# Gated sums of six of eight token groups turned by VectorE in 32x32 blocks, with x and the result moved in the same block order

### What does this kernel compute?

```python
x = L0_attn_z
xn = _layernorm(x, axis=-1)
s = _L0_attn_ref(xn, ln_w, ln_b, W_qkv, b_qkv, W_proj, b_proj)   # xn + proj(attention(layernorm(xn)))
g = _silu(_L0_ffn_ref(xn, W1, b1, W2, b2, Wr, br))
x = x + s * g
```

### What does the change do?

For the groups 0 to 5 TensorE's transposes are gone. VectorE turns each 32x32 block of the gated sum in place of them (`dve.transpose` on 128x512 into ffn, which is free by then), and adds half of it to x_out. A block turned in place leaves feature block `a` of a token on partitions 32a to 32a+31, so x is loaded into x_out, and the result stored from it, in that order: one transfer for each group and feature block, with 32 contiguous features (128 bytes) for each token. There are 24 loads of that kind, issued one in every four blocks from block 40 on, and 24 stores. Groups 6 and 7 stay as they were.

```diff
+TILE = 32
+    x_tiles = x.rearrange("b (g c i) d -> (b g) i c d", i=TILE, c=TG // TILE)
+    out_tiles = out.rearrange("b (g c i) d -> (b g) i c d", i=TILE, c=TG // TILE)
@@ SyncE
-            for g in range(NG):
+            for g in range(BESIDE, NG):
                 sp.dma_start(x_out[:, g, :, :], x_g[g]).then_inc(S("tx"), 16)
+            def tile_rows(g, a):
+                return x_out[a * TILE:(a + 1) * TILE, g, :, :].rearrange("p t d -> p (t d)")\
+                    .rearrange("p (c d) -> p c d", d=TILE)
+            def sp_x_tiles(g, a):
+                sp.dma_start(tile_rows(g, a), x_tiles[g][:, :, a * TILE:(a + 1) * TILE]).then_inc(S("tx"), 16)
+            x_at = {40 + 4 * k: k for k in range(BESIDE * P // TILE)}
             for n in range(BLOCKS):
...
+                if n in x_at:
+                    sp_x_tiles(x_at[n] * TILE // P, x_at[n] % (P // TILE))
             for g in range(NG):
                 wait(sp, "ty", 0, 0, g + 1)
-                sp.dma_start(out_g[g], x_out[:, g, :, :]).then_inc(S("out"), 16)
-            sp.wait_ge(S("out"), 16 * NG)
+                if g < BESIDE:
+                    for a in range(P // TILE):
+                        sp.dma_start(out_tiles[g][:, :, a * TILE:(a + 1) * TILE], tile_rows(g, a))\
+                            .then_inc(S("out"), 16)
+                else:
+                    sp.dma_start(out_g[g], x_out[:, g, :, :]).then_inc(S("out"), 16)
+            sp.wait_ge(S("out"), 16 * (NG - BESIDE + BESIDE * P // TILE))
@@ TensorE
-                ends.setdefault(4 * g + 2, []).append(lambda g=g: y_turn(g))
@@ VectorE
+            def turn_finish(g):
+                if g == 0:
+                    wait(dve, "tx", 0, 0, 16 * (NG - BESIDE + BESIDE * P // TILE))
+                wait(dve, "yg", 0, 0, g + 1)
+                dve.transpose(ffn[:, g, :], y[:, g, :]).then_inc(S("yt"), 1)
+                wait(dve, "yt", 0, 0, g + 1)
+                dst = x_out[:, g, :, :].rearrange("p t d -> p (t d)")
+                dve.scalar_tensor_tensor(dst, ffn[:, g, :], 0.5, dst, ALU.mult, ALU.add).then_inc(S("ty"), 1)
             def finish(g):
-                if g == 0:
-                    wait(dve, "tx", 0, 0, 16 * NG)
-                wait(dve, "tt", 0, 0, g + 1)
+                wait(dve, "tt", 0, 0, g - BESIDE + 1)
...
-                ends.setdefault(4 * g + 2, []).append(lambda g=g: finish(g))
+                ends.setdefault(4 * g + 2, []).append(lambda g=g: turn_finish(g))
```

### Where does the old version spend its time?

The page is one execution under the profiler, slowest core; times in us unless marked ns, Lnnn a source line. Parts: engine busy times, 40 slices in busy tenths (PEclk is TensorE's granted clock), DMA queues, the critical chain, the costliest instruction groups (busy, mean ns, idle before and its releaser), DMA issues.

```text
span 1029.5 us, 17024 instructions
## 1 busy us (share of the span) xinstructions
PE 1008.1 (98%) x5837; PEld 443.0 (43%) x5869; DVE 842.9 (82%) x1283; ACT 859.4 (83%) x1166; POOL 351.1 (34%) x432
## 2 busy tenths in 40 slices
PE   6999999999999999999999999999999999999998
PEld 4676666666666666667222222222222222222222
DVE  5757878878887887785799999999999999999953
ACT  7877667676767767666999999999999999999985
POOL 5795665656575565746200010001000001000010
PEclk9999999999999999999999999999999999999999
DMA  6542322315132231412421222122221222212113
GB/s 198 131 117 60 103 56 59 102 32 145 31 93 69 57 118 33 113 39 69 116 53 50 55 60 57 42 60 54 54 63 43 58 53 53 59 51 57 26 26 88
DMA packets 102955, 72.11 MB, mean 70 GB/s; under 512 B 25737, under 2 KB 87878, under 8 KB 102870
## 3 DMA queue, kind: packets, MB, share of 16 engines
q1 hardware_dynamic: 102870, 71.04, 26.5%
HBM read 53.12 MB, written 15.59 MB: 67 GB/s over the span
## 4 chain that ended last, share of the span: by engine, by line
PE 87%; DVE 5%; issue 2%; ACT 2%; POOL 0%; another core or an unknown queue 0%; DVEq 0%; ACTq 0%; POOLq 0%
PE psum L1044 22%; PE psum L1004 13%; PE psum L989 10%; PE psum L974 6%; PE psum L934 5%; PE psum L936 5%; PE psum L935 5%; PE psum L952 5%; PE psum L960 4%; PE psum L957 4%; PE psum L958 4%; DVE neg_max_half L1321 1%; DVE neg_max_half L1295 1%; DVE neg_max_half L1291 1%; ACT p_ring L855 1%
## 5 line engine op out<-in xcount | busy, mean ns | idle before, releaser
L855 ACT ACTIVATE p_ring<-psum 128x1024 f32<-128x1024 f32 x512 | 494.5, 1031 | 19.6 <-PE psum L1004 9.1
L1291 DVE TENSOR_REDUCE neg_max_half<-psum 128x2 f32<-128x1024 f32 x240 | 294.3, 1226 | 42.3 <-PE psum L989 34.2
L1044 PE MATMUL psum<-p_ring,v_sb 128*9 128x512 f32 x2048 | 267.6, 594 | 0.2 <-ACT o_sb L846 0.2
L1321 DVE TENSOR_REDUCE neg_max_half<-psum 128x1 f32<-128x512 f32 x304 | 200.0, 685 | 74.9 <-PE psum L974 60.2
L812 ACT ACTIVATE h_hi<-psum,cols 128x512 fp32r<-128x512 f32 x192 | 132.4, 690 | 114.8 <-PE psum L936 114.0
L670 POOL TENSOR_TENSOR h_lo<-h_split,h_hi 128x512 fp32r<-128x512 f32 x128 | 166.2, 1300 | 151.8 <-ACT h_split L815 151.4
L1004 PE MATMUL psum<-q_stack,k_stack 51*128 51x512 bf16 x1024 | 201.2, 385 | 1.3 <-ACT p_ring L855 0.7
L989 PE MATMUL psum<-k_max_stack,q_max_stack 48*128 48x512 bf16 x720 | 182.2, 378 | 1.1
L1004 PEld LDWEIGHTS psum<-q_stack,k_stack 51*128 51x128 bf16 x1024 | 49.1, 92 | 296.6 <-ACT p_ring L855 282.7
L1295 DVE TENSOR_REDUCE neg_max_half<-psum 128x1 f32<-128x512 f32 x240 | 161.2, 672 | 0.0
L624 POOL CAST neg_max_parts<-neg_max_rest 128x16 bf16<-128x16 f32 x32 | 6.5, 203 | 448.4 <-DVE neg_max_rest L1304 448.2
(11 more groups left out here) (121 smaller groups left out, 967.9 us busy)
## 6 DMA issues: line engine op xcount, KB each, us to landing
expert_w_bc<-expert_w_dram SPq DMA_DIRECT2D x64, 256.0 KB, 4.9
k_rows_dram<-qk_parts SPq DMA_DIRECT2D x24, 256.0 KB, 2.8
q_max_stack<-q_rows_dram SPq DMA_DIRECT2D x64, 96.0 KB, 2.5
k_max_stack<-k_rows_dram SPq DMA_DIRECT2D x64, 96.0 KB, 2.5
q_stack<-q_rows_dram SPq DMA_DIRECT2D x64, 96.0 KB, 2.5
k_stack<-k_rows_dram SPq DMA_DIRECT2D x64, 96.0 KB, 2.5
q_rows_dram<-qk_parts SPq DMA_DIRECT2D x8, 384.0 KB, 2.6
xz<-in_L_attn_z_dram SPq DMA_DIRECT2D x8, 256.0 KB, 4.9
```

The costliest lines, as they stand in the source:

```text
L855: act.activation(p_sb[:, n % PR, a, :, :].rearrange("p h t -> p (h t)"), scores_at(s), ACT.Exp, scale=SCALE).then_inc(S("P"), 1)
L1044: i = pe.matmul(o_bank[at:at + VR, :], v_sb[:, b * KT + kt, 2 * (p % PB) + hh, :], p_sb[:, n % PR, a, hh, :], start=(kt == 0), stop=(kt == ...
L1291: dve.tensor_reduce(flat[:, at[0]:at[1] + 1:at[1] - at[0]], psum[:, 5 * TG:7 * TG].rearrange("p (u t) -> p u t", u=2), AX.X, ALU.max, nega ...
L1321: dve.tensor_reduce(mx[:, p % MXR, c, hh * NT + t:hh * NT + t + 1], early_bank[m % 2], AX.X, ALU.max, negate=True).then_inc(S("R"), 1)
```

### What were the times without the change?

| | us |
|---|---|
| time, median of 3 runs | 1032.16 (1031.27 to 1032.86) |
| the profiled execution's own time | 1031.52 |
| its span | 1029.5 |
| PE busy | 1008.1 (98%) |
| ACT busy | 859.4 (83%) |
| DVE busy | 842.9 (82%) |
| POOL busy | 351.1 (34%) |
| DMA queue q1, share of 16 engines' span | 26.5% |
| blocks with groups beside them | about 984.5 to 1017.5 |

### What was expected?

TensorE was taken to bound the stage where groups are finished beside the attention, before and after the change. The sum was 1032.2 - 4.0 (transposes) + 0.4 (ScalarE) = 1028.6 us, range 1027.4 to 1035.0.

### What happened to the run time?

The edit hardly moved the run time (-0.45%).

| | before | after |
|---|---|---|
| time, median of 6 (lowest to highest), us | 1032.49 (1031.27 to 1034.68) | 1027.59 (1027.56 to 1029.22) |
| the profiled execution's own time, us | 1031.52 | 1027.56 |
| span, us | 1029.5 | 1025.8 |
| PE busy, us | 1008.1 | 1003.9 |
| DVE busy, us | 842.9 | 847.3 |

The ratio is 0.9955, 95% interval 0.9942 to 0.9968: faster by 0.45%. The medians differ by 4.9 us, the lowest executions and the two traced spans by 3.7 us. The traces account for those 3.7 us; the rest of the 4.9 is spread between executions, mostly of the kernel before.

A forecast was written before the change was run, and what follows sets the result against it.

The forecast's parts named there:

- 6 x 0.66 = 4.0 us: Groups finished beside the attention: TensorE stays the bound, so nearly all the transposes' time, 4.0 us, comes back.
- 0.4 for ScalarE: Blocks beside the attention: about 0.4 us taken off the gain, because ScalarE now has only 0.2 us of slack.
- Two blocks: Attention with groups finished beside it: TensorE's time per two blocks falls from 4.98 to 4.32 us, above ScalarE's 4.1.
- The tail behind the blocks: After the last attention block: the tail is unchanged.
- The turn: VectorE beside the attention: one 128x512 turn, estimated 0.7 us; with three other passes under 3 us of 4.3, off the path.
- The rival: Final stores: 128-byte packets take 29 ns, stores need 22 us, end near 1038 us; slower by over 0.2% had chance 0.23.
- break-even at 22 ns: Final stores: the change breaks even if a 128-byte packet takes about 22 ns.
- The step that missed: Stores after the blocks: 768 packets per engine at 13 ns take 10 us, done near 1020, before group 6's store about 1022.

### Why was the prediction right?

The change was forecast to save 3.6 us (1028.6 us, range 1027.4 to 1035.0). It took 1027.59 us, and the traced spans differ by 3.7 us (1029.5 to 1025.8). That the time came 1.0 us under the forecast lies in the number it started from: the forecast took 3.6 us off a median of 1032.16 us, while the fastest execution of the kernel before took 1031.27 us, and four of the six executions after the change lie within 0.05 us of 3.7 us below that.

- **Main cause.** TensorE bounded the last 13 blocks of attention, where six token groups are finished beside it, and its four transposes of 128x128 took 0.66 us of that bound for each group. Without them, that stretch fell from 32.99 to 29.38 us. Shown from both sides. With the transposes put back beside everything else of the change, and their result unread, the stretch took 32.99 us again and the kernel 1031.38 us, ratio to before 0.9999 (0.9990 to 1.0008). With the transposes taken out of the kernel before and all transfers left alone (VectorE then finishes the six groups from SBUF, and they are stored unturned), the stretch took 29.38 us and the kernel 1027.81 us. What replaced the transposes, six turns on VectorE, 24 loads and 24 stores, cost nothing on the path.
- **Size.** The forecast was nearly all of 6 x 0.66 = 4.0 us, less 0.4 for ScalarE; the stretch gave 3.61 us. Both terms were too small, by about 0.4 us each, and cancelled: that the sum came so close is in part luck. Two blocks were forecast at 4.32 us and took 4.25, 0.73 us less than before and not 0.66, since the score matmuls on either side of the gap now run as one piece (0.54 us for four in place of twice 0.32), against which those ahead of the next projection take 0.38 us in place of 0.32. Six times 0.73 would be 4.4 us. ScalarE took back 0.75 us of it: 0.28 us where it copies a head pair's result (two blocks of 4.53 us), and 0.47 us at the end. From the sixth projection to the first matmul behind the blocks there were 8.11 us before and 7.85 after, so the sixth group gave only 0.26 us; its chain now runs through two of ScalarE's exponentials (1.95 us). The other five gave 3.35 us together: 24.88 us before from the first to the sixth projection, 21.53 after. The tail behind the blocks, forecast as unchanged, took 11.91 us and 11.93.
- **VectorE.** The turn was put at 0.7 us; it took 0.704 us, in step with the gate of the same shape at 0.692. With it the four passes of a group are 2.84 us of 4.25. The Trainium skill, page "VectorE: DVE Perf Modes", section "The three transpose paths", says that VectorE turns 32x32 blocks only, where TensorE turns a full 128x128 into PSUM. In the two traces TensorE's transposes write PSUM and VectorE's turn writes SBUF, and four of the one took 0.66 us where one of the other took 0.704; in this stage the engine's slack decided, not the speed of the turn.
- **A packet's cost.** The rival was that a packet of 128 bytes takes the 29 ns of one of 512, which was said to end near 1038 us, with a break-even at 22 ns. The packet took 13.0 ns (0.772 x 11 us x 16 / 10488), as estimated, so the rival did not come about. Its own figures do not give 1038 us, though: 768 packets of 29 ns from 1007.5 us end at 1029.8 us, the last two stores add 1.9 us (1024 packets on 16 engines), the span ends about 0.7 us after its last packet, and the time is 2 us above the span. That makes an estimated 1034 us, and a break-even near 25 ns. No run here tested either. The Trainium skill, page "DMA: Bandwidth & Descriptors", section "Specifications", gives 512 bytes as the least transfer for line rate; the trace agrees in direction: a packet of a quarter of the bytes took 13.0 ns and not a quarter of 28.4 (0.569 x 3.3 us x 16 / 1056).
- **The step that missed.** The forecast put the 24 small stores at 10 us, 13 ns for each packet, done near 1020 us: it took packets as what sets their pace. It was SyncE's issue: 24 transfers took 13.03 us to issue (1008.16 to 1021.19) while the DMA engines were 77% busy. The trace of the kernel before already had the cost, 0.53 us (median) for each of its eight store issues. The margin before the next store, that of group 6, was 0.95 us and not 2, and the break-even is a number of transfers: with the 24 stores split into 48 of the same packets the span ended at 1035.5 us, 9.7 us later, with the engines 42% busy and the result complete since 1022.86 us. The step did not move the time, because 0.95 us was still left.

### What carries over to other kernels?

Where an engine bounds a stage back to back, moving a small operation to an engine with slack is worth about its duration on the chain, until the next engine closes the gap; read the next engine's need per period first (here 4.1 us against 4.25), and look for places where its work bunches, as ScalarE's did at the end of the blocks. When a layout change cuts few large transfers into many small ones, count the transfers behind the last point where they may start, times the issue time of one (about 0.5 us here), as well as the packets. Stores that all wait for the end of the program's other work on their queue have little slack: here 0.95 us, which by an estimate from the issue time two more transfers would have used up.

### What did the runs show of the hardware that was not expected?

A store's issue cost hardly depended on its size: 0.51 us (median) for 64 KB in 512 packets, 0.45 us for 32 KB in 256, both with 32 partitions, and 0.39 us for each of the last two stores of 256 KB in 512 packets with 128 partitions. Packets of 64, 128 and 512 bytes took on average 10.2, 13.0 and 28.4 to 29.4 ns of an engine's time.

One traced execution took 2.6 us longer than that of the changed kernel, and the difference arose well before the last blocks. It was of the kernel before with the six groups' transposes left out. Its attention began 0.9 us later (first exponential 492.0 us against 491.1 before and after the change) and the clock then fell for a moment, after TensorE had waited 0.52, 0.21 and 0.31 us between short matmuls. Its stretches of 2 us: length, busy us (and count) of PE, PEld (TensorE's weight loads), DVE, ACT and POOL, then PEclk (the granted clock as a share of full speed), DMA share and GB/s:

```profile
494.00:496.00 2.00, 1.27 (x8) 0.30 (x6) 1.44 (x2) 1.67 (x2) 0.38 (x1) 1.00 0.00 0
496.00:498.00 2.00, 1.69 (x13) 0.29 (x11) 1.82 (x2) 2.00 (x3) 0.89 (x1) 0.73 0.24 69
498.00:500.00 2.00, 2.00 (x11) 0.43 (x7) 0.15 (x2) 0.77 (x2) 0.00 (x0) 0.50 0.99 287
500.00:502.00 2.00, 2.00 (x17) 0.43 (x15) 1.68 (x2) 1.35 (x3) 0.00 (x0) 0.92 1.03 294
```

A clock of 0.50 is 1.2 GHz in place of 2.4. The kernels before and after had waits of the same kind at that place (0.53, 0.20 or 0.21, and 0.31 us) and kept 1.00 in their traces, so what made the clock fall stays open. By the first projection this execution was 2.65 us behind the changed kernel's, and it stayed so to the end. The changed kernel's own execution of 1029.22 us has a span of 1027.4 us and a mean granted clock of 0.997, against 1.000 in its traced execution, but no trace, so whether it met the same is open.
